# Both halves of x turned by VectorE, and two subtractions a batch given to GpSimd

**Profiler page.** One profiled execution on the slowest core, in us unless ns is written; L12 is line 12 of the kernel. 1 busy time (PEld: TensorE's weight loads), 2 busy tenths in 40 slices (PEclk: granted clock), 3 DMA queues, 4 the chain that ended last, 5 costly groups with the idle time before them and its releaser, 6 DMA issues.

```text
span 398.4 us, 7261 instructions
## 1 busy us (share of the span) xinstructions
PE 389.9 (98%) x2538; PEld 356.6 (90%) x2538; DVE 356.3 (89%) x349; ACT 256.9 (64%) x321; POOL 51.6 (13%) x78
## 2 busy tenths in 40 slices
PE   8898999999999999999999999999999999999996
PEld 8898999887899999999999999999999999999885
DVE  0699899989998899999999999999999999998830
ACT  2799776746666677676656685677666775765621
POOL 1022020111110101110020011001020101111200
PEclk9999999999999999999999999999999999999999
DMA  8999876997999999998988976999689995644511
GB/s 225 373 314 314 306 160 158 218 242 228 281 260 227 233 210 239 250 228 230 245 270 233 247 184 216 260 226 258 185 252 235 258 224 188 183 133 133 158 54 53
DMA packets 85031, 88.58 MB, mean 222 GB/s; under 512 B 28930, under 2 KB 69890, under 8 KB 84994
## 3 DMA queue, kind: packets, MB, share of 16 engines
q1 hardware_dynamic: 79152, 79.72, 78.3%
q10 hardware_dynamic: 5842, 8.40, 6.2%
HBM read 79.70 MB, written 8.39 MB: 221 GB/s over the span
## 4 chain that ended last, share of the span: by engine, by line
PE 77%; DVE 11%; ACT 5%; DMA 4%; issue 1%; SPq 1%; POOL 0%; DVEq 0%; POOLq 0%
PE second_ps L424 38%; PE first_ps L393 36%; DVE natural L699 2%; DVE w_lo_left L703 2%; ACT masks L495 2%; DMA natural<-in_L_cond_weight_dram 2%; DMA masks<-in_mask_Bx4096x_ik_dram 2%; PE turn_ps L376 2%; DVE masks L684 2%; ACT WT L490 1%; DVE M_lo L692 1%; DVE x_lo L709 1%; DVE h_lo L692 1%; DVE h_lo L720 1%; PE turn_ps L355 1%
## 5 line engine op out<-in xcount | busy, mean ns | idle before, releaser
L393 PE MATMUL first_ps<-x_lo,M_hi 128*128 128x256 f32 x416 | 118.4, 285 | 0.6 <-DVE M_lo L692 0.6
L393 PE MATMUL first_ps<-x_hi,M_lo 128*128 128x256 f32 x416 | 117.7, 283 | 0.0
L393 PE MATMUL first_ps<-x_hi,M_hi 128*128 128x256 f32 x416 | 117.7, 283 | 0.0
L510 ACT CAST M_hi<-masks 128x1024 fp32r<-128x1024 f32 (+1 forms) x57 | 57.6, 1010 | 76.3 <-DVE masks L684 55.6
L684 DVE SCALAR_TENSOR_TENSOR masks<-masks,coeffs,WT 128x1024 f32<-128x1024 f32 x60 | 77.9, 1304 | 13.6 <-ACT WT L490 13.6
L325 POOL TENSOR_TENSOR natural<-natural,ident 32x128 f32<-32x128 f32 x64 | 44.2, 690 | 291.5 <-DMA natural<-in_L_cond_weight_dram 291.5
L393 PEld LDWEIGHTS first_ps<-x_lo,M_hi 128*128 128x128 f32 x416 | 79.7, 192 | 1.9 <-DVE M_lo L692 0.8
L393 PEld LDWEIGHTS first_ps<-x_hi,M_hi 128*128 128x128 f32 x416 | 79.7, 192 | 0.9
L699 DVE STREAM_TRANSPOSE natural<-natural 128x1024 f32<-128x1024 f32 x64 | 78.8, 1234 | 1.6 <-POOL natural L325 1.6
L393 PEld LDWEIGHTS first_ps<-x_hi,M_lo 128*128 128x128 f32 x416 | 79.7, 192 | 0.0
L692 DVE TENSOR_TENSOR M_lo<-masks,M_hi 128x1024 fp32r<-128x1024 f32 (+1 forms) x57 | 67.0, 1175 | 3.5 <-ACT M_hi L510 3.5
(11 more groups left out here) (80 smaller groups left out, 542.1 us busy)
## 6 DMA issues: line engine op xcount, KB each, us to landing
natural<-in_L_cond_weight_dram SPq DMA_DIRECT2D x256, 128.0 KB, 3.8
masks<-in_mask_Bx4096x_ik_dram SPq DMA_DIRECT2D x60, 512.0 KB, 6.7
out_dram<-out_sb ACTq DMA_DIRECT2D x32, 256.0 KB, 4.1
x_nat<-in_x_dram SPq DMA_DIRECT2D x9, 512.0 KB, 7.1
W_nat<-in_L_cond_W_dram SPq DMA_DIRECT2D x8, 512.0 KB, 7.8
x_nat<-in_x_dram SPq DMA_DIRECT2D x80, 32.0 KB, 3.8
natural<-in_mask_Bx4096x_ik_dram SPq DMA_DIRECT2D x4, 512.0 KB, 8.1
natural<-in_x_dram SPq DMA_DIRECT2D x2, 512.0 KB, 9.4
```

The lines of the kernel that those rows point to most:

```text
L393: done = nc.tensor.matmul(acc(b, u), left, right, start=(k == 0 and u % 2 == 0 and j == 0), stop=(k == K - 1 and u % 2 == 1 and j == 2))
L510: done = nc.scalar.copy(part.rearrange("p u (a j) -> p a u j", j=SQ), whole[:, :, u0:u0 + part.shape[1], :])
```

**Timings so far.**

| what | value |
|---|---|
| median of 3 runs | 399.64 us (399.44 to 402.96) |
| the profiled execution | 400.16 us, span 398.4 us |
| busy over the span: PE, DVE, ACT, POOL | 389.9, 356.3, 256.9, 51.6 us |
| busy from 239.20 to 285.00 us, 45.80 us: PE, DVE, ACT, POOL | 45.80, 45.16, 31.23, 6.32 us |
| granted TensorE clock | 1.00 throughout |
| w_lo on VectorE, mean of one | 1284 ns (left half), 1227 ns (right half) |

**Task.**

```python
# first product: a shared W, and a 0/1 mask as a sign matrix
output = jnp.einsum('bsi,oi->bso', x, W) + b
sign = (2 * mask - 1).astype(x.dtype)
diff = jnp.einsum('bsi,bio->bso', x, sign)
x = x + output + diff * coeff[:, None, None]
# second product: a weight matrix picked for each batch
w = weight[adapter_ids]
x = x + jnp.einsum('bsi,boi->bso', x, w)
```

**Patch.** VectorE turns the first half of x too, for batches 3 to 7, so both halves are loaded in blocks, and TensorE's turns of those batches are gone. Of every four w_lo units one (units 14, 18, ... 54; two a batch) is subtracted by GpSimd instead of VectorE, at two places of the batch: after the sum of the fifth iteration, where VectorE does its two transposes, and after the last sum of the eighth, where VectorE does h_lo. GpSimd's additions to the diagonals wait for the iteration's sum as well. ScalarE makes the sign of the eighth iteration ahead of its M_hi, and rounds the first half of x one iteration earlier, from SBUF instead of PSUM.

```diff
+        def is_pooled(g):
+            return 14 <= g < CHUNKS - K and g % 4 == 2
+
+        def pooled_before(g):
+            return sum(map(is_pooled, range(g)))
+
+        def wait_w(engine, g):
+            engine.wait_ge(w_done, g + 1 - pooled_before(g + 1))
+            if pooled_before(g + 1):
+                engine.wait_ge(w_pooled, pooled_before(g + 1))
+
+        def subtract_w_hi(engine, g):
+            return engine.tensor_tensor(w_part(w_lo, g), turned_unit(g), w_part(w_hi, g).bitcast(F32), ALU.subtract)
...
 SyncE
-            def load_x_blocks(b, k):
-                if b == BLOCK_X:
-                    sp.wait_ge(x_turned, turned_count(b - 1, 1) + 1)
-                else:
-                    sp.wait_ge(x_done, half_count(b - 1, 1) + 1)
+            def load_x_blocks(b, half, k):
+                sp.wait_ge(x_turned if b == BLOCK_X else x_done, half_count(b - 1, half) + 1)
...
-                if 3 <= i < 7 and b + 1 < B:
-                    load_x_blocks(b + 1, i - 3)
-                if i == 2 and b + 1 < B:
-                    load_x(b + 1, 0)
+                if b + 1 < B:
+                    if i < 3:
+                        load_x_blocks(b + 1, 0, i)
+                    if i == 2:
+                        load_x_blocks(b + 1, 0, 3)
+                    if 3 <= i < 7:
+                        load_x_blocks(b + 1, 1, i - 3)
 GpSimd
+            def rest_w(g):
+                pool.wait_ge(w_hi_done, g + 1)
+                subtract_w_hi(nc.gpsimd, g).then_inc(w_pooled, 1)
...
-            for g in range(CHUNKS):
+            for g in range(OPEN - 4):
...
+            for n in range(OPEN, CHUNKS + 4):
+                i, g = n % K, n - 4
+                if n < CHUNKS:
+                    pool.wait_ge(sum_done, min(n + 2, CHUNKS))
+                pool.wait_ge(w_diag_added, g)
+                if i == 4 and is_pooled(n - 6):
+                    rest_w(n - 6)
+                if pooled_before(n - 5):
+                    pool.wait_ge(w_pooled, pooled_before(n - 5))
+                add_diagonal(g)
+                if i == 7 and is_pooled(n - 5):
+                    pool.wait_ge(sum_done, n + 3)
+                    pool.wait_ge(w_diag_added, g + 1)
+                    rest_w(n - 5)
 TensorE
                 first(n)
-                if i == 4 and b + 1 < B:
-                    turn_x(b + 1, 0)
 ScalarE
+                if n + 2 < CHUNKS and i == 7:
+                    sign(n + 2)
                 if n + 1 < CHUNKS:
                     round_M(n + 1)
                 round_w(n - 5)
...
-                if n + 2 < CHUNKS:
+                if n + 2 < CHUNKS and i != 7:
                     sign(n + 2)
-                if i == 6 and b + 1 < B:
+                if i == 5 and b + 1 < B:
                     round_x(b + 1, 0)
 VectorE
-            def turn_x_blocks(b):
-                dve.wait_ge(x_loaded[1], DMA * (2 + K // 2 * GRP * (b - BLOCK_X + 1)))
-                nc.vector.transpose(x_blocks, x_blocks).then_inc(x_blocks_turned, 1)
+            def turn_x_blocks(b, half):
+                dve.wait_ge(x_loaded[half], DMA * (2 + K // 2 * GRP * (b - BLOCK_X + 1)))
+                nc.vector.transpose(x_blocks(half), x_blocks(half)).then_inc(x_blocks_turned, 1)
...
                 turn_w(g)
+                if i == 4 and b + 1 < B:
+                    turn_x_blocks(b + 1, 0)
                 if n + 1 < CHUNKS:
                     rest_M(n + 1)
...
-                rest_w(g)
+                if not is_pooled(g):
+                    rest_w(g)
```

More of the change, by code:

```diff
@@ L109, in build @@
         w_done = sem("w_done")
+        w_pooled = sem("w_pooled")
         x_turned = sem("x_turned")
@@ L171, in x_arrives, with x_blocks @@
             return natural[:, :ST, half * HALF:(half + 1) * HALF] if b == 1 else x_nat[:, half, :, :]
-        x_blocks = x_nat[:, 1, :, :].rearrange("p s c -> p (s c)")
+        def x_blocks(half):
+            return x_nat[:, half, :, :].rearrange("p s c -> p (s c)")
         def x_part(tile, h, b):
@@ L183, in half_count @@
             return 2 * half + b if b < 2 else 2 * b + half
-        def turned_count(b, half):
-            return half_count(b, half) if b < BLOCK_X else 2 * BLOCK_X + b - BLOCK_X
         turned_x = turn_ps[:, :, :].rearrange("p n (k s) -> p (n k) s", s=S)
@@ L219, in load_x @@
                 if b >= 2:
-                    sp.wait_ge(x_turned, turned_count(b - 1, half) + 1 if b > 2 else 3)
+                    sp.wait_ge(x_turned, 3)
                 at = slice(half * HALF, (half + 1) * HALF)
@@ L233, in load_unit @@
                 if g >= RING:
-                    sp.wait_ge(w_done, g - RING + 1)
+                    wait_w(sp, g - RING)
                 who = sp.value_load(ids_row[0:1, g // K:g // K + 1], min_val=0, max_val=weight.shape[0] - 1)
@@ L240, in load_unit @@
                                  .rearrange("a (c r) f -> r (a c) f", r=SQ)).then_inc(natural_loaded[g % RING], DMA)
-            def load_x_blocks(b, k):
-                if b == BLOCK_X:
-                    sp.wait_ge(x_turned, turned_count(b - 1, 1) + 1)
-                else:
-                    sp.wait_ge(x_done, half_count(b - 1, 1) + 1)
-                for q in range(GRP):
-                    at = HALF + k * P + q * SQ
-                    sp.dma_start(x_blocks[q * SQ:(q + 1) * SQ, k * S:(k + 1) * S].rearrange("r (g j) -> r g j", j=SQ),
-                                 x[b, :, at:at + SQ].rearrange("(g r) j -> r g j", r=SQ)).then_inc(x_loaded[1], DMA)
+            def load_x_blocks(b, half, k):
+                sp.wait_ge(x_turned if b == BLOCK_X else x_done, half_count(b - 1, half) + 1)
+                for q in range(GRP):
+                    at = half * HALF + k * P + q * SQ
+                    sp.dma_start(x_blocks(half)[q * SQ:(q + 1) * SQ, k * S:(k + 1) * S]
+                                 .rearrange("r (g j) -> r g j", j=SQ),
+                                 x[b, :, at:at + SQ].rearrange("(g r) j -> r g j", r=SQ)
+                                 ).then_inc(x_loaded[half], DMA)
             load_x(0, 0)
@@ L364, in turn_x @@
                 n = half_count(b, half)
-                if b > BLOCK_X:
-                    pe.wait_ge(x_done, half_count(b - 1, 0) + 1)
-                elif b < 2:
+                if b < 2:
                     pe.wait_ge(WT_done, W_BEFORE_X[n])
@@ L415, in second @@
                 if t % ST == 0:
-                    pe.wait_ge(w_done, K * b + 4 * q + 4)
+                    wait_w(pe, K * b + 4 * q + 3)
                 if b or t >= 2:
@@ L528, in round_x @@
                 source = turned_x
[L529 to L532, removed]
+                if b >= BLOCK_X:
+                    act.wait_ge(first_done, K * b - (1 - half) * K // 2)
+                    act.wait_ge(x_blocks_turned, 2 * (b - BLOCK_X) + half + 1)
+                    source = x_blocks(half).rearrange("p (k s) -> p k s", s=S)
                 else:
-                    act.wait_ge(x_turned, turned_count(b, half) + 1)
+                    act.wait_ge(x_turned, half_count(b, half) + 1)
                 nc.scalar.copy(x_half(x_hi, h_hi, b, half), source).then_inc(x_hi_done, 1)
@@ L702, in rest_w @@
                 dve.wait_ge(w_hi_done, g + 1)
-                nc.vector.tensor_tensor(w_part(w_lo, g), turned_unit(g), w_part(w_hi, g).bitcast(F32), ALU.subtract
-                                        ).then_inc(w_done, 1)
+                subtract_w_hi(nc.vector, g).then_inc(w_done, 1)
             def rest_x(b, half):
-                source = x_blocks.rearrange("p (k s) -> p k s", s=S) if b >= BLOCK_X and half else turned_x
+                source = x_blocks(half).rearrange("p (k s) -> p k s", s=S) if b >= BLOCK_X else turned_x
                 dve.wait_ge(x_hi_done, half_count(b, half) + 1)
@@ L799, in _ @@
                     turn_w(g + 1)
-                rest_w(g)
+                if not is_pooled(g):
+                    rest_w(g)
                 if b >= BLOCK_X and i == 1:
-                    turn_x_blocks(b)
+                    turn_x_blocks(b, 1)
                 if b >= BLOCK_X and i == 2:
```

**Outcome.** Change in run time: -0.78%.

The kernel after took 397.03 us (median of 21 executions, 394.85 to 404.11), the kernel before in the same comparison 399.62 us (399.13 to 402.96). The ratio, which leaves out the three executions of the kernel after above 400 us as disturbed and stands for 3.1 us where the medians differ by 2.6, is 0.9922, 95% interval 0.9907 to 0.9937: faster by 0.8%. The other 18 executions of the kernel after spread from 394.85 to 398.44 us. The profiled one is among the shortest, 395.54 us with a span of 393.8 us.

What follows compares the result with a forecast made beforehand. TensorE was taken to set the time from the main loop's first batch on, if VectorE keeps up: 399.64 us less 4.35 us of turns is 395.3, plus 0.1 us for waits makes 395.4 us, range 394.6 to 398.4.

Steps and rivals of the forecast that it cites:

- 5 x 0.87 = 4.35 us: TensorE's main loop: eight turns of x's first half, 0.87 us between two products, vanish for batches 3 to 7.
- The greater chance, 0.54: Whole kernel: chance given to faster by over 1%, below 395.64 us; within 1% got 0.40, slower by over 1% 0.06.
- 0.1 us for waits at the seams: Whole kernel: allowance for waits added to the sum of 395.3 us, giving 395.4 us.
- the bare sum: Whole kernel: 399.64 - 4.35 = 395.3 us, before any allowance for waits.
- VectorE kept up: Main loop: one more transpose, two w_lo fewer make VectorE's batch 43.96 us, against a period of 44.93.
- the bound of 3.6 us: GpSimd's subtraction of 1024 columns: estimated upper bound, eight times the 0.45 us of a 128-column add.
- The feared overhang of 1.2 us: Beside VectorE's two transposes (2.4 us): GpSimd's subtraction, at its bound, would last 1.2 us longer than they do.
- The strongest way against: Five batch boundaries: GpSimd's subtraction overlong or delaying h_lo, M_lo some 2 us late each, about 400 us; no separate chance.
- h_lo should start no later: Batch boundary: VectorE loses a w_lo ahead of h_lo and the sign comes earlier, so no later start; room 1.1 us.

**Why the prediction was right, and where 1.6 us of the gain went.**

**The main cause of the gain is that TensorE's turns of x are gone, and this was sized right.** In the kernel before, TensorE's products follow each other with hardly a gap from 102 us on, with one piece of 0.87 us for the eight turns in each of five batches. The forecast was 5 x 0.87 = 4.35 us off 399.64 us. Put back alone, in a kernel whose loads of x came in large transfers, turns of the same length raised the time from 395.01 to 399.62 us, that is by 4.61 us at the median and 4.43 us between the lowest executions.

**The time was in the range, but the point was too low.** Forecast were 395.4 us in a range of 394.6 to 398.4; measured were 397.03 us, ratio 0.9922 (0.9907 to 0.9937), so 2.6 us were gained at the median (3.1 us by the ratio) instead of 4.2, and the time is 1.6 us above the forecast. The greater chance, 0.54, was put on a gain of over 1%, and it stayed at 0.8%. The step that missed is the last term, "0.1 us for waits at the seams": it should have been about 1.7 us by the median (397.03 - 395.3) and 1.2 us by the ratio. The forecast counted the work of the engines and nothing for the loads, though the change cuts the load of x's first half from one transfer of 512 KB with packets of 2 KB into 16 of 32 KB with packets of 128 bytes.

**What the runs showed in its place: the form of the loads costs the missing time, as far as medians show it.** With the small transfers of both halves taken away and the work of all engines kept, the median was 395.01 us, against 395.3 of the bare sum; with this done for the first half alone it was 395.73 us. Over all runs, 12 of 28 executions with one or both halves in packets of 2 KB took at most 395.3 us, but 3 of 33 of the changed kernel, and the medians of the two sets are 395.5 and 397.3 us. No single kernel of these settles it, for the interval of each ratio overlaps that of the changed kernel. GpSimd and VectorE meeting at memory, the other explanation, was left as it was in all of them, so it is not what held the time at 397 us. A sign of it in the traces is SyncE's queue: from 102 to 330 us it waited for buffers for 45.4 us before and 2.2 us after. It works in order, so a slow stretch of issues makes everything behind it late.

**A late load costs its wait and a stretch at the lower clock.** In an execution of 399.65 us two issues took 1.61 and 1.19 us, where 0.45 us is the median, and the last block of x landed 3.6 us after VectorE had come to its transpose. VectorE works in order too, M_lo came behind it, and TensorE waited 2.5 us. Behind the wait the granted clock was 0.51 from 263.0 to 266.4 us (1.2 in place of 2.4 GHz), and 24 products took 4.57 us instead of 2.87. The two parts make 4.2 us, against 4.1 us by which this span exceeds that of the execution of 395.54 us. So a single late load can undo the whole gain of an execution. In the kernel with large transfers for both halves, an execution of 399.89 us did the same with a late piece of a weight matrix: 3.1 us of waiting, then 7.33 us for products that took 5.47 us a little later. Of the 33 executions of the changed kernel, the five with a mean granted clock of 0.996 or less are among the seven longest (399.65 to 404.11 us); only one of them was profiled.

**Asking for x earlier is no remedy.** With the same 16 loads one iteration earlier, the wait for x was gone, but ScalarE waited 8.8 us for masks in the fastest execution, where it waited 2.8 us in the profiled one of the changed kernel, and the median was 400.3 us, the whole gain lost. So the order of the loads matters, too: the same packets and issues, only moved, cost 3 us more. How the late masks add up to these 3 us was not traced.

**How much is issues and how much is packets is only partly settled.** All 32 issues a batch kept but packets of 2 KB gave 395.66 us, between the 395.01 us of large transfers and the 397.03 us of the kernel as changed. By the medians the packets are the greater part, but the 95% intervals of the ratios (0.9862 to 0.993, 0.9848 to 0.9936, 0.9907 to 0.9937) overlap. The Trainium skill, "DMA: Bandwidth & Descriptors", section "Why small descriptors are slow (HBM only)", gives as reasons a fixed overhead of some 3 cycles for each packet inside the transfer engine and a fixed 32 bytes of descriptors for each of its operations. The runs agree in direction, with landings of 3.2 us at the median for packets of 2 KB and 3.7 us for 128 bytes, but no run here shows that overhead by itself.

**VectorE kept up, as forecast, and only thanks to GpSimd's share.** Forecast were 43.96 us of work in a period of 44.93; measured were 43.94 us of 44.90 in the window of the new profile that answers to the one the forecast was made from (236.5 to 281.4 us), and 43.3 us as the mean of six batches. With all w_lo left to VectorE, and the loads as in the changed kernel, the median was 400.29 us, ratio 0.9994 (0.9961 to 1.0026), with TensorE waiting for M_lo. So in this kernel the turns pay only because two subtractions leave VectorE.

**GpSimd's subtraction was bounded safely.** Its length had no row before; the bound of 3.6 us, eight times an add of 128 columns, stood against 2.41 us measured. The Trainium skill's "GPSIMD Engine Reference", section "3.1 Elementwise — side-by-side cycle accounting", has 4,497 ns for a `tensor_tensor` add of 2,048 columns; an estimate from it, half for 1,024, is 2.25 us, and the trace's 2.41 us is near that. The feared overhang of 1.2 us past the two transposes did not come: they take 2.4 us together.

**The strongest way against, GpSimd holding VectorE off h_lo at each of five batch boundaries (about 400 us), did not happen.** h_lo took 3.21 us with the subtraction beside it, 3.22 us before. That VectorE's two-input operations do meet GpSimd is seen too: GpSimd's add to a diagonal took 0.46 us beside h_lo or a transpose and 1.3 us beside M_lo, and a sum of a mask that began while such an add ran took 1.49 us instead of 1.28. The Trainium skill has the rule for this in "SBUF — State Buffer", section "Who interferes with whom": an instruction of VectorE with two SBUF inputs contends with GpSimd's reads, and one with at most one, outside VectorE's two-port modes, does not. The trace agrees: the subtractions took 2.41 us both beside the transposes, which have one input, and beside h_lo, which takes one of its two tensors from PSUM.

**"h_lo should start no later" missed by a little.** VectorE loses a w_lo ahead of h_lo at the boundary of two batches, so h_lo was to start no later. At the boundary read, it began 3.70 us ahead of TensorE's next product before and 3.44 us after, as the sum ahead of it was stretched to 1.49 us; the room for the second chunk's M_lo shrank from 1.09 to 0.84 us. It cost TensorE nothing in that execution.

**What to carry to other kernels.**

When work leaves the engine that sets the end, the sum of busy times gives the best executions, not the usual one: look also at what the new form of the work asks of the queue that issues loads. The queue's waits for free buffers show its slack. Where they are small (here 2.2 of 228 us), an added transfer can make whatever load stands behind it late, and here moving it earlier made the masks late in place of x. Slack is no safeguard by itself: with 34.9 us of it a large transfer still came 2.5 us late. Count a stall of the matrix engine at more than its wait when the granted clock falls behind it (here 1.7 us on top of 2.5). To find such a cost, keep the arithmetic and change only the shape of the transfers.

**What had not been expected of the hardware.**

- In the main loop one issue on SyncE's queue takes about 0.42 to 0.45 us whether it moves 32 KB in 16 rows of 2 KB, 32 KB in pieces of 128 bytes, or a mask of 512 KB, and 0.32 us for the 128 KB loads of weights; but single ones of x took up to 1.9 us, and transfers of 1,024 small packets had a median of 1.15 us.
- The kernel's time became more scattered: the middle half of its 21 executions spans 2.0 us (396.26 to 398.29), that of the kernel before 1.1 us (399.40 to 400.46), and with the turns put back and large transfers nine of twelve executions lie within 399.17 to 400.34 us.
- In the two longer executions that were traced closely, TensorE's clock was granted at half just behind a wait of 2.5 and of 3.1 us, which added 1.7 and 1.9 us to the 24 products behind it.
